# A graph network's last attention in one backward sweep, with its dense output pass moved to earlier stages

### What does this kernel compute?

```python
h = max(layernorm(x), 0);  x = x + _L0_gnn_ref(h, ...)      # graph convolution
h = max(layernorm(x), 0);  x = x + _L1_gnn_ref(h, ...)      # attention over 4 rules
h = max(layernorm(x), 0);  x = x + _L2_gnn_ref(h, ...)      # two relational convolutions
h = max(layernorm(x), 0);  x = x + _L3_gnn_ref(h, ...)      # the last attention

def _L3_gnn_ref(feat, W_attn, b_attn, w_out, src, dst):
    h_src = feat[src]
    h_dst = feat[dst]
    hc = jnp.concatenate([h_src, h_dst], axis=-1)
    hc = jnp.tanh(hc @ W_attn.T + b_attn)
    e = hc @ w_out
    m = jax.ops.segment_max(e, dst, num_segments=N)
    ex = jnp.exp(e - m[dst])
    denom = jax.ops.segment_sum(ex, dst, num_segments=N)
    alpha = ex / denom[dst]
    return jax.ops.segment_sum(alpha[:, None] * h_src, dst, num_segments=N)
```

### What does the change do?

The last attention becomes one backward sweep, `layer3`: it keeps a running maximum, a running sum of the weights and a running weighted sum of features (rescaled when the maximum rises), scatters at each destination's first edge, and stores the running state. A new short stage, `carry_state`, mends the destination that is open at each partition's start. `softmax` and `weighted` are no longer called for this layer. The dense pass is split: `convolution(False)` adds `x` and the constant rows and stores `x_kept`; `relational(False)` makes the root product, adds `x_kept` and stores to `out`.

```diff
 
 
+def passing(eng, chunks, step):
+
+    pairs = chunks // 2
+    step(None, at(0, 0))
+    step(at(0, 0), at(0, 1))
+    step(at(0, 1), at(0, 2))
+    with eng.Fori(1, pairs) as i:
+        for k in range(2):
+            step(at(i, k), at(i, k + 1))
+    step(at(pairs, 0), None)
+
+
+def following(eng, chunks, first, second):
+
+    pairs = chunks // 2
+    for k in range(3):
+        first(at(0, k))
+    for k in range(2):
+        second(at(0, k))
+        first(at(0, k + 3))
+    with eng.Fori(1, pairs - 1) as i:
+        for k in range(2):
+            second(at(i, k))
+            first(at(i, k + 3))
+    for k in range(3):
+        second(at(pairs - 1, k))
+
...
-                    where(out_idx[:, :], dst_f[:, :], last[:, :])
+                    st.link(dve.tensor_scalar(row_no[:, :], same_prev[:, :], -1.0, 1.0, ALU.mult, ALU.add))
+                    st.link(dve.scalar_tensor_tensor(row_no[:, :], dst_f[:, :], float(N), row_no[:, :],
+                                                     ALU.is_lt, ALU.mult))
+                    where(out_idx[:, :], dst_f[:, :], row_no[:, :])
                     dve.sem_inc(listed, 1)
...
+                        else:
+
+                            free(sp, n_made, c)
+                            sp.dma_start(nx[c.k][0:parts(c), :].rearrange("p (t d) -> p t d", d=D),
+                                         nodes_of(A["x"], c)).then_inc(nx_in[c.k], 16)
 
                     def late(c):
                         ready(sp, s_ready, c)
                         sp.dma_start(edge_cols(result, c), (s if first else y)[c.k][:, :, :]).then_inc(s_out[c.k], 16)
+                        if not first:
+                            ready(sp, ny_ready, c)
+                            sp.dma_start(nodes_of(x_kept, c), ny[c.k][0:parts(c), :, :]).then_inc(ny_out[c.k], 16)
+                    if not first:
+                        sp.wait_ge(blank, 1)
                     streamed(sp, CH, loads, early, late)
...
+                        if not first:
+                            ready(act, n_made, c)
+                            free(act, ny_out, c, 16)
+                            nc.scalar.activation(ny[c.k][:, :, :], o_ps[c.k][:, :].rearrange("p (t d) -> p t d", d=D),
+                                                 ACT.Copy).then_inc(ny_ready[c.k], 1)
...
+                            ready(pe, nx_in, c, 16)
+                            free(pe, ny_ready, c)
+                            for half in range(2):
+                                part = slice(half * T * D, (half + 1) * T * D)
+                                nc.tensor.matmul(o_ps[c.k][:, part], ident[:, :], nx[c.k][:, part],
+                                                 start=True, stop=False, skip_group_check=True)
+                                last = add_row(o_ps[c.k][:, part], ADD_INACTIVE)
+                            last.then_inc(n_made[c.k], 1)
                     leading(pe, CH, turn_rows, product)
...
+                            free(sp, nht_ready, c)
+                            sp.dma_start(nz[c.k][:, :], z_nodes[bass.ds(c.index, 1)]
+                                         .rearrange("o p n -> (o p) n")).then_inc(nz_in[c.k], 16)
+                            if isinstance(c.half, int) and c.half == 0:
+                                keep(c)
...
+                        if not first:
+                            ready(sp, ny_ready, c)
+                            sp.dma_start(nodes_of(out, c), ny[c.k][0:parts(c), :, :]).then_inc(ny_out[c.k], 16)
+                            if not (isinstance(c.index, int) and c.index + 2 >= CH):
+
+                                keep(at(c.half + 1, c.k))
+
+                    def keep(c):
+                        sp.dma_start(nx[c.k][0:parts(c), :].rearrange("p (t d) -> p t d", d=D),
+                                     nodes_of(x_kept, c)).then_inc(nx_in[c.k], 16)
+                    if not first:
...
+                            ready(act, nz_in, c, 16)
+                            free(act, n_made, c)
+                            nc.scalar.activation(nht[c.k][:, :], nz[c.k][:, :], ACT.Relu, bias=bn_col[:, 1:2],
+                                                 scale=bn_col[:, 0:1]).then_inc(nht_ready[c.k], 1)
...
+                        if not first and not (isinstance(c.index, int) and c.index == 0):
+                            inactive(prev(c))
+
+                    def inactive(c):
+
+                        ready(pe, nht_ready, c)
+                        ready_prev(pe, ny_ready, c)
+                        for j in range(TN // 2):
+                            last = nc.tensor.matmul(o_ps[:, j * P:(j + 1) * P], nht[c.k][:, j * P:(j + 1) * P],
+                                                    wblock[:, ROOT2, :], start=True, stop=True)
+                        last.then_inc(n_made[c.k], 1)
 
...
+                        if not first:
+                            ready(dve, n_made, c)
+                            ready(dve, nx_in, c, 16)
+                            free(dve, ny_out, c, 16)
+                            dve.tensor_tensor(ny[c.k][:, :, :].rearrange("p t d -> p (t d)"), o_ps[:, :],
+                                              nx[c.k][:, :], ALU.add).then_inc(ny_ready[c.k], 1)
                     skewed(dve, st, CH, front, middle, back, finish, lag=2)
...
-                        ready(sp, h_ready, c)
-                        sp.dma_start(behind_cols(rows(hs3), c), h[c.k][:, :, 0, :]).then_inc(h_out[c.k], 16)
-
-                        free(sp, nht_ready, c)
-                        sp.dma_start(nz[c.k][:, :], z_nodes[bass.ds(c.index, 1)]
-                                     .rearrange("o p n -> (o p) n")).then_inc(nz_in[c.k], 16)
-                        free(sp, n_made, c)
-                        sp.dma_start(nx[c.k][0:parts(c), :].rearrange("p (t d) -> p t d", d=D),
-                                     nodes_of(A["x"], c)).then_inc(nx_in[c.k], 16)
 
                     def late(c):
-                        ready(sp, ny_ready, c)
-                        sp.dma_start(nodes_of(out, c), ny[c.k][0:parts(c), :, :]).then_inc(ny_out[c.k], 16)
-
-                    sp.wait_ge(blank, 1)
+                        ready(sp, s_ready, c)
+                        sp.dma_start(behind_cols(rows(state3), c), s[c.k][:, :, :]).then_inc(s_out[c.k], 16)
+
                     streamed(sp, CH, loads, early, late)
...
+                    def put(c):
+                        take_rows(pool, to, out_all, to_in, scattered, c, behind_cols)
+                        ready(pool, y_ready, c)
+                        pool.sem_inc(begun, 1)
+                        for t in range(T):
+                            scatter_valid(pool, out, to[c.k][:, t:t + 1], y[c.k][:, t, :]).then_inc(scattered[c.k], 16)
+                    following(pool, CH, get, put)
...
+                    def weigh(c):
+
+                        act.wait_ge(powered, c.index + 1)
+                        for t in range(T):
+                            last = nc.scalar.activation(wh[c.k][:, t, 0:D], h[c.k][:, t, 0, :], ACT.Copy,
+                                                        scale=power[c.k][:, 0, t:t + 1])
+                        last.then_inc(weighed[c.k], 1)
+
+                    def step_on(c, nxt):
+                        if c is not None:
+                            turn_out(c)
+                        if nxt is not None:
+                            squares(act, xc[nxt.k][:, :, :], sq[nxt.k][:, :, :], centred, squared, nxt)
+                        if c is not None:
+                            ready(act, argued, c)
+                            nc.scalar.activation(power[c.k][:, :, :], power[c.k][:, :, :],
+                                                 ACT.Exp).then_inc(powered, 1)
+                        if nxt is not None:
+                            deviation(act, var[nxt.k][:, :], sd[nxt.k][:, :], summed, rooted, nxt)
+                        if c is not None:
+                            weigh(c)
+                    passing(act, CH, step_on)
 
                 @block.tensor
...
-                        ready(pe, nht_ready, c)
-                        ready(pe, nx_in, c, 16)
-                        free(pe, ny_ready, c)
-                        for j in range(TN // 2):
-                            nc.tensor.matmul(o_ps[c.k][:, j * P:(j + 1) * P], nht[c.k][:, j * P:(j + 1) * P],
-                                             wblock[:, ROOT2, :], start=j % 4 == 0, stop=False,
-                                             skip_group_check=True)
-                            nc.tensor.matmul(o_ps[c.k][:, j * P:(j + 1) * P], ident[:, :],
-                                             nx[c.k][:, j * P:(j + 1) * P], start=False, stop=False,
-                                             skip_group_check=True)
-                        for half in range(2):
-                            last = add_row(o_ps[c.k][:, half * T * D:(half + 1) * T * D], ADD_INACTIVE)
```

(113 more changed lines are left out.)

192 lines of the change are left out of this document (132 added, 60 removed).

### What does the profiler show before the change?

How to read it: one execution, slowest core, us unless ns; L and a number is a source line. 1 busy time by engine, 2 the same in 40 slices (tenths; PEclk the granted TensorE clock), 3 DMA queues, 4 the chain that set the end, 5 groups by cost and what they waited for, 6 DMA issues and landing times. The chain is left out here.

```text
span 6620.1 us, 85973 instructions
## 1 busy us (share of the span) xinstructions
PE 3607.0 (54%) x21651; PEld 3203.4 (48%) x21674; DVE 4605.5 (70%) x9318; ACT 1774.8 (27%) x3389; POOL 3293.0 (50%) x3462
## 2 busy tenths in 40 slices
PE   6425532222225777894001888886999588884000
PEld 3212222222225777894001888886999576763000
DVE  9868856645556888886886788875777577775332
ACT  0013321110002333331332333332333244442000
POOL 6534457767774433430002455425666355552777
PEclk8756665555556777765555899897899666665555
DMA  2136633323334444440223677756777599993332
GB/s 49 38 107 187 186 107 78 79 58 48 48 47 96 109 102 101 103 105 21 84 90 100 141 151 157 154 125 111 159 155 153 137 231 225 232 233 106 92 91 77
DMA packets 649193, 773.30 MB, mean 117 GB/s; under 512 B 321338, under 2 KB 340994, under 8 KB 649136
## 3 DMA queue, kind: packets, MB, share of 16 engines
q1 hardware_dynamic: 543512, 671.85, 30.6%
q0 software_dynamic: 100928, 99.76, 19.5%
q10 hardware_dynamic: 4696, 1.07, 0.1%
HBM read 427.94 MB, written 348.54 MB: 117 GB/s over the span
## 5 line engine op out<-in xcount | busy, mean ns | idle before, releaser
L793 POOL DMA_INDIRECT a_g<-sum0b,a_idx x392 | 382.6, 976 | 550.3 <-DVEq L1715 435.8
L793 POOL DMA_INDIRECT ra_g<-act,ra_idx x392 | 404.7, 1032 | 396.6 <-DVEq L2243 281.3
L366 PE MATMUL c_t_ps<-ident,turn 128*128 128x128 f32 x4 | 1.9, 475 | 1022.0 <-DVEq L356 1022.0
L793 POOL DMA_INDIRECT a_g<-sum2b,a_idx x392 | 382.1, 975 | 351.4 <-DVEq L2566 237.0
L804 POOL DMA_INDIRECT out<-w_y,w_idx x392 | 400.6, 1022 | 228.0 <-issue 119.6
L793 POOL DMA_INDIRECT rb_g<-sum2a,rb_idx x392 | 400.1, 1021 | 222.9 <-issue 109.7
L366 PEld LDWEIGHTS c_t_ps<-ident,turn 128*128 128x128 f32 x4 | 0.7, 183 | 1023.1 <-DVEq L356 1023.1
L1766 PE MATMUL a_m_ps<-wrel,a_by_rel 128*128 128x64 f32 x3136 | 484.1, 332 | 0.0
L1766 PEld LDWEIGHTS a_m_ps<-wrel,a_by_rel 128*128 128x128 f32 x3136 | 478.5, 247 | 0.0
L793 POOL DMA_INDIRECT cb_g<-sum0a,cb_idx x392 | 409.9, 1046 | 133.6 <-issue 124.4
L793 POOL DMA_INDIRECT ca_g<-x_info,ca_idx x392 | 376.8, 961 | 159.9 <-issue 114.6
(11 more groups left out here) (532 smaller groups left out, 11149.4 us busy)
## 6 DMA issues: line engine op xcount, KB each, us to landing
x_info<-nf_x SPq DMA_DIRECT2D x48, 528.0 KB, 2.7
z_nodes<-nf_z SPq DMA_DIRECT2D x49, 512.0 KB, 3.2
a_nz<-z_nodes SPq DMA_DIRECT2D x49, 512.0 KB, 5.6
nf_x<-in_x SPq DMA_DIRECT2D x48, 512.0 KB
a_nx<-in_x SPq DMA_DIRECT2D x48, 512.0 KB, 6.3
out<-a_ny SPq DMA_DIRECT2D x48, 512.0 KB
xs<-ca_g SPq DMA_DIRECT2D x49, 256.0 KB
sum0a<-ca_s SPq DMA_DIRECT2D x49, 256.0 KB, 2.8
```

The source lines that it names most:

```text
L366: nc.tensor.transpose(result[:, 0:P], turn[:, :], ident[:, :]).then_inc(turned, 1)
L793: return pool.indirect_dma_start(out=tile, out_offset=None, in_=dram_t, in_offset=bass.IndirectOffsetOnAxis(ap=idx, axis=0))
```

### How fast was the old version?

| what | value |
|---|---|
| median of 3 runs | 6625.26 us (6597.21 to 6632.9) |
| the profiled execution | 6621.9 us, span 6620.1 us |
| PE busy | 3607.0 us, 54% of the span |
| DVE (VectorE) busy | 4605.5 us, 70% |
| ACT (ScalarE) busy | 1774.8 us, 27% |
| POOL (GpSimd) busy | 3293.0 us, 50% |
| DMA moved | 773.30 MB, mean 117 GB/s |
| mean granted TensorE clock | 0.674 of full speed |

### What was expected?

The prediction took GpSimd to bound the one sweep and DMA at 217 GB/s the relational stage. Its terms (attention, relational stage, convolution, structure stage), 6625 - 235 + 105 + 15 + 5 = 6515, gave 6510 us, range 6410 to 6600.

### What happened to the run time?

The edit cost 1.5% of the run time.

The changed kernel took 6709.95 us (median of 4 runs, 6700.74 to 6722.05) against 6611.24 us for the kernel before in the same comparison: ratio 1.0148, 95% interval 1.0108 to 1.0188. It is slower by 1.5%, where 1.7% faster had been forecast; the time lies above the range.

A forecast was written before the change was run, and what follows sets the result against it.

The forecast's parts named there:

- the relational stage's limit: Second relational stage: 1.5 MB more a chunk moves at 217 GB/s, about 16.4 us instead of 14.3; adds 105 us.
- a slower outcome: One sweep a serial loop at 27 us a chunk, relational stage 3 us a chunk slower: about 6755 us; slower chance 0.07.
- TensorE's new products: Second relational stage: the dense pass gives PE a further 1.3 us a chunk.
- the first attention sweep: Last attention before the change: first sweep, about 840 us or 17 us a chunk, held by DMA (0.89, 217 GB/s).
- The one sweep: Last attention: GpSimd's gathers and scatters take 23 us a chunk, 1130 us for 49; falls from 1417 to about 1180.
- Filling, draining and the carry: Last attention, beside the one sweep's 1130 us: 30 us for filling and draining, 20 for the carry.
- each index copy: Last attention's one sweep: two index copies of 0.6 us in GpSimd's about 22 us a chunk.
- The convolution: Second convolution: takes 1 MB a chunk beside gathers that hold it, at a low DMA share; adds 15 us.

### Why was the prediction wrong?

**The main cause.** In its new place the dense pass costs about ten times what it cost in the old. Taken out of the kernel before, it saved 24 us (6607.87 to 6583.76 us; in the traces the last attention became 30 us shorter); taken out of the changed kernel, it saved 266 us (6709.95 to 6443.91 us). The one-sweep attention by itself gained 140 us (6583.76 to 6443.91 us, both without the dense pass). So the loss splits into -24 - 140 + 266 = +102 us against the 6607.87 us of the kernel before in that comparison; in the first comparison it was 99 us, against 6611.24. Of the 266 us, 219 fell in the second relational stage (933.6 us, and 715.0 without the dense pass) and 40 in the second convolution (610.9 and 570.6 us). And 163 us came from the place of one ScalarE activation: with it moved behind the copy of the root products, and all work kept, the relational stage took 770.9 us instead of 933.6, and the kernel 6553.19 us, 0.8% faster than before. So most of the loss was order and not work.

**The step that failed: the relational stage's limit.** The prediction added 2.1 us a chunk (105 us) because DMA would cap the stage at 217 GB/s. It grew by 4.6 us a chunk (223 us), and TensorE held it, busy 90% of the time. With the dense transfers cut to one partition it took 924.6 us instead of 933.6, so they hold next to nothing; with the activation moved, the same bytes went at 237 GB/s. What happened instead: ScalarE waits in program order until TensorE has finished the dense products two chunks back, runs the dense activation (1.24 us), and only then copies the root products that TensorE needs to go on. TensorE stalled 47 times, 57 us in all. The prediction had named a slower outcome, with 3 us more a chunk in this stage and a sweep that runs as a serial loop at 27 us a chunk; the stage was worse than that, and the sweep was not such a loop. Of the 209 us by which the parts came out worse than forecast, 118 are this stage's, 66 the last attention's and 25 the convolution's.

**The clock made it about three times dearer.** The stage's granted clock fell from 0.87 to 0.78 (the two levels are 1.2 and 2.4 GHz); in one stretch it was 1.00 for 33 us in which TensorE was busy 29.49 us with a stall of 1.1 to 1.2 us in each chunk, and then 0.53 for 18 us with no gap at all. The same 3136 relation matmuls took 486.5 us instead of 396.5. Two runs show that the stalls do this and not the amount of work. With seven of eight dense products left out the clock fell further, to 0.72, and the stage took 877.2 us, only 56 less. And in the kernel before, one unused activation ahead of that copy, with nothing added for TensorE, lowered the clock to 0.71 and lengthened the stage from 710.9 to 862.0 us. The section "A second HAM failure mode: psum-queue depth-cycling" of the Trainium skill's page "TensorE: Matmul & The Clock Gate" says that frequent short idles between groups of matmuls can make the clock swing between its two levels, with the loss in throughput between bursts. The trace agrees: in the changed kernel's stage, after its first 60 us, the clock fell to half 19 times, each time right behind such a stall, and its mean was 0.78, against 0.90 with 7 us of these stalls. The same page of the Trainium skill, under "Architectural detail: the array is 16× 32×32, not 1× 128×128", calls ScalarE's queue strictly first in, first out. The trace agrees, with the copies starting at 5004.19 us only behind the activation at 5003.04.

**What stays open about the clock.** The sum of the stalls doesn't give the price. The kernel before had 29 us of short waits in this stage at a clock of 0.87, and with the unused activation it had 30 us of stalls at 0.71. What differs in the traces is the single wait: over 1 us long were 9 waits in the kernel before, 25 with the unused activation and 47 in the changed kernel, but 4 with the activation moved. But not each of those was followed by a fall (19 falls for 47), and with the activation moved three of the five falls came behind waits of 0.6 to 1.0 us. The half clock mostly lasted 17 us in the changed kernel, but 3 us in six of ten falls of the kernel before, and 41 us in six of 14 with the unused activation. No run separates the length of a wait from how often it comes.

**A mis-sized term.** TensorE's new products had been put at 1.3 us a chunk. They are 16 recorded matmuls for the 8 in the source and take 2.0 us at full clock; on average it was 2.58 us, 126 us in all. With the activation moved they took 106 us, and the stage stayed 60 us longer than before (770.9 against 710.9): the rest was made up by a slightly higher clock (0.90 against 0.87) and by 16 us less of idle time on TensorE.

**What the dense pass had cost in the attention.** The prediction took the first attention sweep to be limited by DMA (0.89 of the engines). Without the dense pass that sweep was 30 us shorter of 830, with DMA at 0.52 of the engines instead of 0.88, so DMA was not its main limit. VectorE was busy 600 us in both; that its chain of dependent steps set the pace, and the dense pass ran in its shadow, is read from the traces and was not tried alone. A busy DMA share was read as a limit, twice, where no row showed an engine waiting on it: that sweep's large wait was GpSimd's for VectorE (237 us), not the reverse.

**The one sweep.** That GpSimd would hold it, with 8 gathers and 8 scatters at about 23 us a chunk, was right (23.7 measured). The gain was 169 us and not 235. Filling, draining and the carry took 89 us (63 before the first scatter, 26 from the last one on), where 50 had been put, and the sweep between took 1161 us and not 1130. The scatters, at 1192 ns, were slower than the 1022 of the old second sweep, and each index copy took 0.2 us and was followed by 0.9 us of waiting, where 0.6 us had been put for it.

**The convolution.** It grew by 40 us and not 15; without the dense part it took 570.6 us again. GpSimd waited 34 us for loads of indices (3 us before):

```profile
L834 POOL DMA_INDIRECT cb_g<-sum0a,cb_idx x392 | 407.4, 1039 | 158.2 <-issue 124.1 <-DMA cb_idx<-idx_last 34.1
```

In program order SyncE issues these loads only after the dense store, and that waits for TensorE and ScalarE. So the trace points to order here too and not to bandwidth (130 GB/s in this stage); this was read from the trace and not tried alone.

### What carries over to other kernels?

Before moving work into a stage, find which engine holds it and walk through the program order of every in-order queue that feeds this engine: an instruction that waits for late work must not stand ahead of a copy that the busy engine needs soon. On TensorE a stall of about 1 us a chunk can cost more than itself, since the granted clock can fall for the work behind it: removing 50 us of such stalls took 163 us off the stage, and putting in 30 us of them added 151 us. And a high DMA share says that DMA is used, not that anything waits for it: look for the wait.

### What did the runs show of the hardware?

- TensorE's granted clock fell to half in a stage in which it was busy 90% of the time, and stayed there for some 17 us of unbroken work, most times. In the changed kernel and its variants, and in the kernel before with the unused activation, stages with 30 to 57 us of stalls behind ScalarE's copy ran at 0.71 to 0.78, one with 7 us at 0.90. The kernel before, with 29 us of mostly shorter waits, ran at 0.87.
- Fewer matmuls per chunk gave a lower clock (0.72 against 0.78) while the stalls' cause stayed.
- DMA carried 237 GB/s over a whole stage (0.93 of the engines) without slowing TensorE (relation matmuls 293 ns each, as in the kernel before), in the run with the activation moved; the attention sweep's 217 GB/s had been no ceiling.
